# Layer 1 of a two-layer attention kernel: TensorE's values, sums and shift gathered into one stretch per pair of heads

### What does this kernel compute?

```python
qkv = jnp.einsum('nsd,fd->nsf', x.reshape(n, s, d), qkv_w)
...
scores = jnp.einsum('bnse,bnske->bnsk', q, kg) * scale
attn = jax.nn.softmax(scores, axis=-1)
o = jnp.einsum('bnsk,bnske->bnse', attn, vg)
...
out = jnp.einsum('nsd,fd->nsf', o, out_w)
```

### What was edited?

On TensorE, the values of pair p - 1 (all five units) now come in one stretch behind the scores of (p, 1), after the sums of pair p - 2 and the shift of pair p + 1. The last two pairs are finished separately. ScalarE's copies and VectorE's inversion move accordingly, and a shift from pair 3 on no longer waits for the copy of the sums just issued.

```diff
--- before.py
+++ after.py
@@ -1088,12 +1088,14 @@
                 for u in range(UNITS[1]):
                     if p or u:
                         exponential(1, p, u)
-                    if u == 2 and p:
+                    if u == 1 and p > 1:
+                        sums_copy(1, p - 2, 0)
+                    if u == 1 and p:
                         out_copy(1, p - 1, 0)
-                    if u == 4 and p:
-                        sums_copy(1, p - 1, 0)
-                        if p >= LATE:
-                            out_hi(1, p - LATE, 0)
+                    if u == 3 and p == LAST:
+                        sums_copy(1, LAST - 1, 0)
+                    if u == 4 and p >= LATE:
+                        out_hi(1, p - LATE, 0)
                     if (p, u) == (1, 0):
                         weight_hi(1, CHUNKS - 1)
             last_out(1)
@@ -1470,12 +1472,13 @@
                     widen(p + 2)
                 if p >= LATE:
                     normalise(1, p - LATE, 0)
-                if p:
-                    invert(1, p - 1, 0)
+                if p > 1:
+                    invert(1, p - 2, 0)
                 if p >= LATE:
                     out_lo(1, p - LATE, 0)
                 if p == 1:
                     weight_lo(1, CHUNKS - 1)
+            invert(1, LAST - 1, 0)
             invert(1, LAST, 0)
             for p in range(PAIRS - LATE, PAIRS):
                 normalise(1, p, 0)
@@ -1607,7 +1610,7 @@
 
                 pe.wait_ge(wide_ok, pair_no(f, p))
                 maxima_read()
-                banks_free()
+                banks_free(int(f == 1 and p > 2))
                 for t in range(OWN_QT if f else QT):
                     last = nc.tensor.matmul(mx_all[:, t * 128:(t + 1) * 128],
                                             wide_at(f, p)[:, t // 2, t % 2 * 128:t % 2 * 128 + 128],
@@ -1941,15 +1944,18 @@
             for n, (p, u) in enumerate(every):
                 if n:
                     scores(1, p, u)
-                if n % 2 and n > 1:
-                    values(1, *every[n - 3])
-                    values(1, *every[n - 2])
-                if u == 2 and p < LAST:
-                    shift(1, p + 1)
-                if u == 3 and p:
-                    sums(1, p - 1, 0)
-            values(1, *every[-2])
-            values(1, *every[-1])
+                if u == 1:
+                    if p > 1:
+                        sums(1, p - 2, 0)
+                    if p < LAST:
+                        shift(1, p + 1)
+                    if p:
+                        for e in range(UNITS[1]):
+                            values(1, p - 1, e)
+                if (p, u) == (LAST, 3):
+                    sums(1, LAST - 1, 0)
+            for e in range(UNITS[1]):
+                values(1, LAST, e)
             pe.wait_ge(prob_ok, unit_no(1, LAST, UNITS[1] - 1))
             for c in range(CT):
                 pe.wait_ge(o_lo_ok, part_no(1, c, 0))
```

### Where does the old version spend its time?

How to read it: one execution, slowest core, us unless ns; L and a number is a source line. 1 busy time by engine, 2 the same in 40 slices (tenths; PEclk the granted TensorE clock), 3 DMA queues, 4 the chain that set the end, 5 groups by cost and what they waited for, 6 DMA issues and landing times.

```text
span 650.1 us, 10302 instructions; the slowest of 8 cores (649.1 to 650.1 us)
## 1 busy us (share of the span) xinstructions
PE 642.2 (99%) x4144; PEld 462.2 (71%) x4144; DVE 351.5 (54%) x461; ACT 275.3 (42%) x323; POOL 228.0 (35%) x112
## 2 busy tenths in 40 slices
PE   9999999999999999999999999999999999999997
PEld 3677778888887555556555555558888989996676
DVE  4845434255554556766657642372677356416852
ACT  0533336233215747576575466540025212245520
POOL 0000000000004988787897879860020000006520
PEclk9999999999999999999999999999999999999999
DMA  8214545111044454353524436435602111121112
GB/s 255 89 49 154 129 170 146 48 50 49 1 66 73 68 104 83 62 96 58 103 45 71 77 89 143 96 101 146 210 1 97 47 52 50 49 78 37 35 49 97
DMA packets 51022, 55.68 MB, mean 86 GB/s; under 512 B 33824, under 2 KB 35872, under 8 KB 50976
## 3 DMA queue, kind: packets, MB, share of 16 engines
q1 hardware_dynamic: 50784, 54.91, 33.5%
q10 hardware_dynamic: 192, 0.13, 0.1%
HBM read 32.89 MB, written 7.91 MB: 63 GB/s over the span
## 4 chain that ended last, share of the span: by engine, by line
PE 89%; POOL 5%; DMA 2%; DVE 2%; ACT 1%; issue 1%; SPq 0%; POOLq 0%; ACTq 0%
PE score L1494 15%; PE score L1495 14%; PE score L1496 14%; PE score L1642 13%; PE lot L1706 13%; PE lot L1567 9%; POOL acc_second L841 2%; POOL acc L841 2%; DMA xin<-x_t 2%; PE lot L1727 2%; PE lot L1531 1%; PE lot L1494 1%; PE lot L1496 1%; PE lot L1495 1%; PE lot L1612 1%; PE score L1758 1%
## 5 line engine op out<-in xcount | busy, mean ns | idle before, releaser
L978 ACT ACTIVATE prob<-score 128x1024 f32<-128x1024 f32 (+4 forms) x119 | 107.3, 912 | 79.6 <-PE score L1642 78.5
L1209 DVE TENSOR_REDUCE max_part<-lot 128x1 f32<-128x512 f32 x144 | 93.6, 686 | 46.9 <-PE lot L1567 42.9
L1706 PE MATMUL lot<-prob,v 128*64 128x512 f32 (+4 forms) x504 | 105.1, 548 | 0.0
L1642 PE MATMUL score<-q_hi,k_both 64*128 64x512 f32 (+4 forms) x476 | 102.2, 379 | 0.8 <-ACT prob L978 0.8
L841 POOL TENSOR_TENSOR acc<-acc,prob 128x1024 f32<-128x1024 f32 x38 | 94.8, 2496 | 13.8 <-ACT prob L978 8.9
L841 POOL TENSOR_TENSOR acc<-prob 128x1024 f32<-128x1024 f32 x7 | 18.5, 2643 | 185.6 <-ACT prob L978 183.9
L841 POOL TENSOR_TENSOR acc_second<-acc_second,prob 128x1024 f32<-128x1024 f32 x30 | 73.1, 2438 | 15.9 <-ACT prob L978 12.0
L1567 PE MATMUL lot<-k_both,q_hi 64*128 64x512 f32 (+2 forms) x240 | 76.0, 405 | 0.6 <-issue 0.3
L1642 PEld LDWEIGHTS score<-q_hi,k_both 64*128 64x128 f32 (+1 forms) x476 | 61.2, 183 | 20.2 <-issue 9.5
L1706 PEld LDWEIGHTS lot<-prob,v 128*64 128x64 f32 (+1 forms) x504 | 31.6, 136 | 52.3 <-issue 41.3
L1108 DVE TENSOR_TENSOR w_lo<-raw,w_hi 128x1536 fp32r<-128x1536 f32 x22 | 42.6, 1938 | 48.2 <-ACT w_hi L867 48.2
(11 more groups left out here) (152 smaller groups left out, 1332.8 us busy)
## 6 DMA issues: line engine op xcount, KB each, us to landing
raw<-weights SPq DMA_DIRECT2D x24, 768.0 KB, 4.9
g_mem<-g SPq DMA_DIRECT2D x6, 1024.0 KB, 4.8
packed<-b_hi SPq DMA_DIRECT2D x96, 64.0 KB, 2.4
packed<-b_lo SPq DMA_DIRECT2D x96, 64.0 KB, 2.4
kept<-r_mem SPq DMA_DIRECT2D x24, 128.0 KB, 3.0
xr<-x_t SPq DMA_DIRECT2D x6, 512.0 KB, 6.7
xin<-x_t SPq DMA_DIRECT2D x5, 512.0 KB, 7.9
b_lo_raw<-g_mem SPq DMA_DIRECT2D x12, 128.0 KB, 3.8
```

The source lines that it names most:

```text
L978: nc.scalar.activation(prob_at(ug, keys, b - a), score_at(slot_at_unit(f, ug))[0:keys, :, 0:b - a], ACT.Exp, scale=SCALE).then_inc(prob_ok, 1)
L1209: nc.vector.reduce_max(max_part[:, t, part, h:h + 1], lot[:, (2 * (n - IN_V) + h) % 3, :], AX.X)\
L1642: return nc.tensor.matmul(out_of(h), w, x, start=(k == 0), stop=(k == parts - 1))
L1706: last = nc.tensor.matmul(lot[rows_of(h), bank, at:at + b - a], (v1 if f else v)[0:keys, t, p * 128 + 64 * h:p * 128 + 64 * h + 64], prob[ ...
```

### How fast was the old version?

| what | value |
|---|---|
| time, median of 3 | 651.88 us (651.53 to 652.92) |
| profiled execution: time, span | 651.93 us, 650.1 us |
| PE busy | 642.2 us (99%) |
| DVE, ACT, POOL busy | 351.5 us (54%), 275.3 us (42%), 228.0 us (35%) |
| granted TensorE clock | 0.999 to 1.0 on every core |

### Faster or slower?

The edit cost 1.6% of the run time.

The changed kernel takes 662.79 us, against 651.88 us before: a ratio of 1.0163 (95% interval 1.0151 to 1.0174), 10.9 us slower. The profiled execution took 662.53 us.

The account below looks back on a forecast made before the run. TensorE was taken to bound the stretch: four cycles saving 0.25 us each give 1 us, pair 0 takes back 0.6 us, the last pair gains 0.3 us. The sum, -0.7 us, gives 651.2 us, range 649.6 to 652.8.

Parts of the forecast that it names:

- TensorE bounds the stretch, and a pair saves 0.25 us: TensorE, shift to shift: 6.83 us a pair, almost no idle time; less switching minus new waits saves about 0.25 us.
- 1.0 us of switching saved: TensorE, per pair: leaving the scores once instead of four or so times saves an estimated 1.0 us.
- 0.70 us of new waits: TensorE idle per pair: 0.45 us before unit 4, 0.1 before the next pair's unit 0, 0.15 before its last pass.
- the wait forecast before that unit's last pass: Next pair's unit 0: 0.15 us, as the 0.68 us subtraction starts only after VectorE has copied unit 2's exponential.
- round trips: TensorE leaving the scores and returning: three fewer per pair, about 0.33 us each with draining and refilling.
- the later sums, inversion and normalisation cost nothing: VectorE and GpSimd: these move off their latest moments; nothing shows TensorE waited long for them; no term in the sum.
- Pair 0, which has no values to put between its scores, takes back 0.6 us: Pair 0: no values between its scores while ScalarE still converts weights there; 0.6 us taken back.
- The last pair gains 0.3 us: Last pair: its sums fill one wait, gaining 0.3 us.
- The strongest way to the other side: Unit 2's subtraction and exponential 0.5 us later per pair, behind ScalarE's output copy; over five pairs about 653.5 us.

### Why was the prediction wrong?

The forecast was 651.2 us, within 649.6 to 652.8 us; 662.79 us was measured. The main cause is a loop between VectorE and SyncE's DMA queue. The change inverts the sums of a pair one pair later, and leaves its normalisation where it was. In VectorE's program the inversion of pair p-2 now stands directly behind the normalisation of pair p-3, and that normalisation waits for the spread of the inversion one turn before: 1.75 us to invert, eight DMAs issued 0.63 us apart, 1.9 us or more from the start of the last to its landing. The turns took 8.64 and 9.34 us where TensorE needs 6.6 us a pair. With the inversion put ahead of the normalisation and everything else of the change kept, the slowest of cores 4 to 7 went from 658.6 to 659.9 us back to a median of 652.0 us (649.95 us before the change). With the inversion alone moved late in the kernel before, layer 1, from its first score to the end of a core's span, grew from 70.1 to 70.4 us to 75.9 to 77.7 us.

Point by point:

- **TensorE bounds the stretch, and a pair saves 0.25 us: right as a difference in three of the four cycles from pair to pair, not in its terms.** From shift to shift the pairs went from 6.83 to 6.58 us. The forecast took an estimated 1.0 us of switching saved, less 0.70 us of new waits. By distances between starts on core 2 the new waits come to an estimated 0.42 us: the scores of unit 4 start 0.46 us behind the pass before them (600.37, 600.83 us) where such a pass otherwise follows after 0.11 us, those of the next pair's unit 0 0.15 us instead of 0.08 us (601.13, 601.28 us), and the wait forecast before that unit's last pass is not there. So what was saved is an estimated 0.67 us. The kernel before left its scores seven times in two pairs, so two and a half round trips a pair went and not three. Both terms were too large, and that their difference came out is partly luck. In the fourth cycle, with the first normalisation in it, unit 4 waited 0.49 us instead of 0.19 us, and from sums to sums the cycle took 7.7 to 7.8 us on cores 0, 3 and 5 (7.1 to 7.2 us with the inversion put ahead), against 6.6 us in the three others.
- **The failed step: the later sums, inversion and normalisation cost nothing, since nothing shows that TensorE waited long for them before.** That was read from a kernel in which inversion and normalisation lay 12.75 us apart. What counts is the distance afterwards, and it was never set against the spread's length: from the end of the inversion to the normalisation the spread needs 6.4 us, and with the inversion itself 8.1 us, more than one pair. On core 0, whose clock stayed whole until the output projection, layer 1 grew by 8.27 us (70.20 to 78.47). Of this, 2.63 us lie before the output projection, where ScalarE's exponentials queue behind the late normalisation (0.4 us of it remained with the inversion put ahead). The other 5.64 us lie in it: 3.80 us idle before the fourth block and, right behind that wait, two stretches of 2 us at a mean clock of 0.61 and 0.54, so that 39% of the one and 46% of the other, 1.7 us together, were lost.
- **Pair 0, which has no values to put between its scores, takes back 0.6 us: as forecast where the clock stayed whole, mis-sized where it fell.** On the six cores with a whole clock the waits there are 0.42, 0.34 and 0.44 us, 1.2 us in all, where the kernel before had one of 0.62 us: 0.6 us more. On cores 1 and 2 the clock then fell to 0.50, the values of pair 0 took 3.80 us instead of 2.27 us, and the shift of pair 3 came 2.7 us later than on the others (on core 2 17.31 us behind the first score, on core 0 14.65 us). With the loop opened this was the larger rest: with the inversion put ahead the slowest of cores 4 to 7 had a median of 652.0 us, and with the values of pair 0 put back between scores as well 650.2 us.
- **The last pair gains 0.3 us: not seen.** The loop held up its exponentials (1.53 us of wait on the slowest core). With the inversion put ahead that wait is gone, but the output projection still starts 41.55 to 41.84 us behind the first score on the cores whose clock stayed whole, against 41.27 to 41.29 us before; pair 0's 0.6 us, three cycles at -0.25 us and the fourth at 0.3 us make an estimated 0.15 us of that, so the end gained nothing there either.
- **The strongest way to the other side named was ScalarE's output copy delaying the exponential of unit 2, 653.5 us: not what happened.** In the steady pairs that exponential starts at 600.24 us, 0.05 us after its scores are done (600.19 us), as the copy ends just then (600.20 us). The true way was a chain over VectorE, SyncE's queue and ScalarE, with VectorE busy for 54% and ScalarE for 42% of the span.

With the loop open and pair 0 filled the kernel is level with the one before (650.2 against 649.95 us on the slowest of cores 4 to 7). The 0.25 us of the steady pairs is real, and the beginning and the end of the six pairs eat it up.

The Trainium skill, DMA: Bandwidth & Descriptors, section Rules for kernel authors, says to issue a DMA early and to wait on its semaphore late, so that its fixed setup cost overlaps with compute. By that rule the change goes the wrong way, and the trace agrees: the normalisation of pair 0 moved from 12.75 to 8.12 us behind its inversion, and 1.77 us of that were now a wait for the DMA (3.32 and 4.62 us in the next two pairs).

### What carries over to other kernels?

When a producer is moved later, write down the whole way from it to its consumer, each DMA issue and the landing included, and set it against the distance in the new order, not against waits in the old profile; a consumer and the next producer in one in-order program, with a DMA between them, make a loop whose turn can be longer than the busiest engine's. If it is, try first to put the next producer ahead of the consumer. And where a regrouping saves switches in the steady state, price the first and the last round by themselves: with six rounds they decide.

### What did the runs show of the hardware?

- DMAs of 32 KB issued one after the other on SyncE's queue start 0.63 to 0.64 us apart (604.43, 605.07 us), so that the eighth starts 4.4 us after the first; the issue, not the landing 1.9 us after the start of the eighth, was the longer part of the spread.
- Now and then such a landing takes 3.7 to 4.0 us instead of 1.9 us. In the four profiles with the inversion put ahead of the normalisation this was so on 3 of 32 cores, each time for the last DMA of pair 0's spread (3.73, 3.77 and 3.99 us), and TensorE waited 1.95 to 2.20 us for it.
- Waits of 0.34 to 0.44 us, two or three in a row, came before a fall of the granted clock to 0.50 on some cores and not on others (two of eight in the changed kernel, and none of sixteen where values stood between them). Behind single waits of 1.4 to 1.5 us it fell on three of the changed kernel's cores, behind those of 1.9 to 4.2 us in its output projection on all eight; with the inversion alone moved late, waits of 2.85 and 3.35 us there left it whole on two cores.
- The Trainium skill, TensorE: Matmul & The Clock Gate, section What's actually happening, names two states of the clock gate, 1.2 and 2.4 GHz. The changed kernel's stretches of one microsecond agree, with 0.50 and 1.00 and values between them only where it changed. In later runs cores also stood at 0.81 for some 15 us on end (cores 0 to 3, with the inversion put ahead), which is neither of the two.
